# Choosing the tokens of each expert: running sums that begin anew in each row, and one comparison for sign and rank

### What does this kernel compute?

```python
x = x + attention(layernorm(x))            # x: 8 x 4096 x 512, linear attention
h = layernorm(x)
gate_logits = einsum('bnd,de->bne', h, gate_w)         # e = 8 experts
gates = sinkhorn(gate_logits)                          # 8 rounds
gate_values, routed_idx = top_k(swapaxes(gates, -2, -1), n // e)   # 512 tokens of each batch and expert
hard = gate_values > 0.5
out_e = routed(h, routed_idx) @ experts * gate_values  # the value is 1 or 0 here
out = zeros.at[routed_idx].set(out_e)                  # where several experts chose a token, the last one stands
x = x + out
```

### What was edited?

A mask of 128 x 1024 in float16, zero in the first element of each row of 32 and one elsewhere, is written by GpSimd into a tile that the attention has done with. Each scan runs in two halves with this mask as its multiplier, so that its sum begins anew in each row; the tile `prev` with the sums of the row before, and the subtractions of it, go. ScalarE's copy of the signs multiplies them by 8192. The sign plus the running sum of the equal gates is then compared with the limit in one operation, where before the gates above the limit, the equal ones and their rank each had one.

```diff
@@ -170,7 +170,8 @@
         cnt = sb("cnt", [P, 2], F16)
         need1 = sb("need1", [P, 2], F32)
         spread = sb("spread", [P, 2 * P], F32)
-        prev = sb("prev", [P, BX], F32)
+        row_mask = g_hi[:, :, :].rearrange("p c n -> p (c n)")[:, 0:KX // 2]
+        SIGN = 8192.0
         excl = sb("excl", [P, BX], F32)
         base_i = sb("base_i", [P, BX], I32)
         tile_i = sb("tile_i", [P, BX], I32)
@@ -585,6 +586,9 @@
                 pass
 
             pool.wait_ge(s_sq, K)
+            row_mask_r = row_mask.rearrange("p (r t) -> p r t", t=TB)
+            nc.gpsimd.memset(row_mask_r[:, :, 0:1], 0.0)
+            nc.gpsimd.memset(row_mask_r[:, :, 1:TB], 1.0)
             nc.gpsimd.iota(iota_l, [[0, HT], [1, P]], base=0, channel_multiplier=0, **I).then_inc(s_const2, 1)
 
             def times_inverse_sums(r, h):
@@ -840,7 +844,7 @@
                 act.wait_ge(s_sgT, q + 1)
                 nc.scalar.activation(sign.rearrange("p (g r h u c) -> p g u h r c", g=2, h=4, u=2, c=HT // 4)[:, q // 2, q % 2],
                                      bank[1 + q][:, 0:w].rearrange("p (h r c) -> p h r c", h=4, c=HT // 4),
-                                     ACT.Copy).then_inc(s_sgc, 1)
+                                     ACT.Copy, scale=SIGN).then_inc(s_sgc, 1)
 
             for q in range(4):
                 g = q // 2
@@ -1220,15 +1224,16 @@
                 b = a.bitcast(F16)
                 return b[:, 0:KX], b[:, KX:2 * KX]
 
-            def starts(scan):
-
-                ends = rows2(scan)[:, :, TB - 1]
-                V.tensor_copy(prev[:, 1:BX], ends[:, 0:BX - 1])
-                chain(V.memset(prev[:, 0:1], 0.0))
-                chain(V.tensor_tensor(part[:, :], ends, prev[:, :], ALU.subtract))
-                V.engine_nop().then_inc(s_part, 1)
-
-            above, equal = lg16[:, 0:KX], lg16[:, KX:2 * KX]
+            def sums_in_rows(scan, a):
+
+                dve.wait_ge(s_const2, 5)
+                for h in range(2):
+                    c = slice(h * KX // 2, (h + 1) * KX // 2)
+                    ins = V.tensor_tensor_scan(scan[:, c], row_mask, a[:, c], 0.0, ALU.mult, ALU.add)
+                chain(ins)
+                V.tensor_copy(part[:, :], rows2(scan)[:, :, TB - 1]).then_inc(s_part, 1)
+
+            ranked, equal = lg16[:, 0:KX], lg16[:, KX:2 * KX]
             (prefix, low), (flag, chosen) = f16(Cw), f16(A)
 
             for j in range(X):
@@ -1238,15 +1243,11 @@
 
             dve.wait_ge(s_sgc, 4)
             chain(V.tensor_single_scalar(equal, sign, 0.0, ALU.is_equal))
-            chain(V.tensor_tensor_scan(prefix, one1[:, :].to_broadcast([P, KX]), equal, 0.0, ALU.mult, ALU.add))
-            starts(prefix)
-            V.tensor_single_scalar(above, sign, 0.0, ALU.is_lt)
-            chain(V.scalar_tensor_tensor(lim[:, :], prev[:, :], 1.0, need[:, :], ALU.add, ALU.add))
+            sums_in_rows(prefix, equal)
+            V.tensor_tensor(ranked, sign, prefix, ALU.add)
             dve.wait_ge(s_sum, 2 * ROUNDS + 1)
-            chain(V.tensor_tensor(lim[:, :], lim[:, :], total, ALU.subtract))
-            chain(V.tensor_tensor(rows2(low), rows2(prefix), of_row(lim[:, :]), ALU.is_lt))
-            chain(V.tensor_tensor(low, low, equal, ALU.mult))
-            chain(V.tensor_tensor(chosen, above, low, ALU.add))
+            chain(V.scalar_tensor_tensor(lim[:, :], need[:, :], 1.0, total, ALU.add, ALU.subtract))
+            chain(V.tensor_tensor(rows2(chosen), rows2(ranked), of_row(lim[:, :]), ALU.is_lt))
 
 
             chain(V.tensor_tensor(chosen, chosen, flag, ALU.mult))
@@ -1267,8 +1268,7 @@
             chain(ins)
 
 
-            chain(V.tensor_tensor_scan(prefix, one1[:, :].to_broadcast([P, KX]), active, 0.0, ALU.mult, ALU.add))
-            starts(prefix)
+            sums_in_rows(prefix, active)
             dve.wait_ge(s_sum, 2 * ROUNDS + 2)
             counts = bank[0][:, BX:2 * BX].rearrange("p (b j) -> p j b", b=B)
 
@@ -1296,9 +1296,8 @@
             V.tensor_copy(tile_f[:, :], tile_i[:, :])
 
             chain(V.tensor_tensor(xb(off_f), xb(off_i), win_x[:, :].unsqueeze(2).to_broadcast([P, X, B]), ALU.add))
-            chain(V.tensor_tensor(lim[:, :], bank[0][:, 0:BX], prev[:, :], ALU.subtract))
-            chain(V.tensor_tensor(lim[:, :].rearrange("p (b j) -> p j b", b=B), lim[:, :].rearrange("p (b j) -> p j b", b=B),
-                                  xb(off_f), ALU.add))
+            chain(V.tensor_tensor(lim[:, :].rearrange("p (b j) -> p j b", b=B),
+                                  bank[0][:, 0:BX].rearrange("p (b j) -> p j b", b=B), xb(off_f), ALU.add))
 
             chain(V.tensor_tensor(xb(sel), xb(tile_f), mask[:, :].unsqueeze(2).to_broadcast([P, X, B]), ALU.mult))
             chain(V.tensor_reduce(dest[:, :], sel[:, :].rearrange("p (j b) -> p b j", j=X), AX.X, ALU.add))
```

### Where does the old version spend its time?

How to read it: one execution, slowest core, us unless ns; L and a number is a source line. 1 busy time by engine, 2 the same in 40 slices (tenths; PEclk the granted TensorE clock), 3 DMA queues, 4 the chain that set the end, 5 groups by cost and what they waited for, 6 DMA issues and landing times.

```text
span 1133.4 us, 26906 instructions
## 1 busy us (share of the span) xinstructions
PE 976.8 (86%) x7874; PEld 721.3 (64%) x7875; DVE 964.9 (85%) x2202; ACT 795.8 (70%) x2151; POOL 714.4 (63%) x1173
## 2 busy tenths in 40 slices
PE   7999999999999999999856754423599999999994
PEld 6989888888888889888422332303455555555552
DVE  4999999999999999999777788889777777777773
ACT  3559999899899989989864478705556556555552
POOL 7776668778787877878449940000156666676664
PEclk9999999999999999999978865556989999999998
DMA  5546777777677777776483100000145545455441
GB/s 173 158 141 227 254 243 246 243 251 259 236 257 244 250 248 249 257 241 229 199 341 111 37 1 0 1 0 1 31 139 166 168 166 165 160 176 164 169 148 42
DMA packets 59325, 192.45 MB, mean 170 GB/s; under 512 B 10462, under 2 KB 10462, under 8 KB 59232
## 3 DMA queue, kind: packets, MB, share of 16 engines
q1 hardware_dynamic: 42912, 143.30, 36.8%
q0 software_dynamic: 16320, 47.98, 12.9%
HBM read 103.43 MB, written 93.32 MB: 174 GB/s over the span
## 4 chain that ended last, share of the span: by engine, by line
PE 55%; DVE 15%; issue 12%; POOL 10%; ACT 4%; DVEq 1%; POOLq 1%; DMA 1%; SPq 0%; ACTq 0%
PE bank L1453 8%; PE q_banks L1467 6%; PE q_banks L1469 6%; PE q_banks L1468 6%; PE bank L1491 4%; PE q_banks L1491 4%; POOL big L638 3%; POOL qT L603 2%; PE bank L1671 2%; PE q_banks L1693 2%; PE q_banks L1694 2%; PE q_banks L1695 2%; PE bank L1695 2%; PE bank L1693 2%; PE bank L1694 2%
## 5 line engine op out<-in xcount | busy, mean ns | idle before, releaser
L1467 PE MATMUL q_banks<-w_hi,y_pair 128*128 128x200 f16 x1024 | 258.0, 252 | 1.2 <-DVE y_pair L965 1.1
L1468 PE MATMUL q_banks<-w_lo,y_pair 128*128 128x200 f16 x1024 | 258.0, 252 | 0.0
L1469 PE MATMUL q_banks<-w_hi,y_pair 128*128 128x200 f16 x1024 | 258.0, 252 | 0.0
L638 POOL DMA_INDIRECT big<-out_dram,idx_g x104 | 106.6, 1025 | 173.1 <-issue 170.9
L701 ACT ACTIVATE squares<-big,mvx 128x512 f16<-128x512 f32 x256 | 183.7, 724 | 13.2 <-DVE big L976 12.9
L965 DVE TENSOR_TENSOR y_pair<-bank,y_pair 128x512 f16<-128x512 f32 x256 | 175.0, 684 | 19.3 <-ACT y_pair L694 18.7
L694 ACT ACTIVATE y_pair<-bank 128x512 f16<-128x512 f32 x256 | 153.0, 597 | 50.4 <-PE bank L1453 49.7
L1453 PE MATMUL bank<-ident,y 128*128 128x128 f32 x1024 | 155.2, 275 | 1.6 <-POOL y L477 1.3
L1453 PEld LDWEIGHTS bank<-ident,y 128*128 128x128 f32 x1024 | 126.1, 141 | 47.2 <-POOL y L477 3.2
L955 DVE BATCH_NORM_STATS2 stats<-big 128x6 f32<-128x512 f32 x220 | 150.0, 683 | 0.0
L629 POOL DMA_INDIRECT out_dram<-big,idx_s x100 | 102.1, 1021 | 71.8 <-issue 69.6
(11 more groups left out here) (300 smaller groups left out, 2635.9 us busy)
## 6 DMA issues: line engine op xcount, KB each, us to landing
big<-in_L_attn_x_dram SPq DMA_DIRECT2D x128, 512.0 KB, 4.3
out_dram<-big SPq DMA_DIRECT2D x128, 512.0 KB, 2.9
big<-in_L_ffn_experts_dram SPq DMA_DIRECT2D x8, 1024.0 KB, 5.4
big<-out_dram,idx_g POOLq DMA_INDIRECT x104, 3.4
out_dram<-big,idx_s POOLq DMA_INDIRECT x100, 2.8
big<-in_L_attn_wo_dram SPq DMA_DIRECT2D x2, 128.0 KB, 2.8
big<-in_L_attn_wq_dram SPq DMA_DIRECT2D x1, 128.0 KB, 2.6
big<-in_L_attn_wk_dram SPq DMA_DIRECT2D x1, 128.0 KB, 2.8
```

The costliest lines, as they stand in the source:

```text
L638: pool.indirect_dma_start(xg[:, j], None, rows, bass.IndirectOffsetOnAxis(ap=idx_g[:, j:j + 1], axis=0), bounds_check=B * N - 1, oob_is_er ...
L1467: nc.tensor.matmul(o, y_hi[:, k % 4, f], w_hi[:, c, w], start=c == 0, stop=False)
L1468: nc.tensor.matmul(o, y_hi[:, k % 4, f], w_lo[:, c, w], start=False, stop=False)
L1469: ins = nc.tensor.matmul(o, y_lo[:, k % 4, f], w_hi[:, c, w], start=False, stop=c == CH - 1)
```

### What were the times without the change?

| what | value |
|---|---|
| median of 3 runs | 1133.95 us (1132.69 to 1135.32) |
| the profiled execution: its time, its span | 1135.13 us, 1133.4 us |
| busy: PE, DVE, ACT, POOL | 976.8, 964.9, 795.8, 714.4 us |
| chain that ended last, 700 to 800 us: L1241, L1270, L1247, L1311 | 4.4%, 4.4%, 2.3%, 2.3% |
| chain that ended last, 700 to 800 us: issue | 16.2% |
| IOTA of L588 on POOL, 128 x 2048 f16 | 580.06 us, 1.92 us |

### Faster or slower?

New time over old: 0.9965, so close to no change.

With the change the kernel takes 1129.97 us (median of 6 runs, 1128.45 to 1131.34) against 1134.0 us of the kernel before (6 runs, 1132.69 to 1135.32). The ratio is 0.9965, its 95% interval 0.9955 to 0.9975: faster by 4.0 us, with the interval reaching from 2.8 to 5.1 us. The time lies in the stated range.

A forecast was written before the change was run, and what follows sets the result against it. VectorE working alone between the limit search and the first gather was taken to bound the kernel. Savings of 2.9 + 0.37 + 0.33 less 0.2 made 3.4 us, giving 1130.6 us, range 1128.8 to 1132.6 us.

The forecast's parts named there:

- VectorE alone sets the pace here: Between the search for the limits and the gather of the first rows: time taken from VectorE's chain returns at the end.
- First pass: From the first small copy after the scan to the product with the flags: 7.04 us become 4.15, so 2.9 go.
- TensorE's sum of the row ends: In the first marking of gates: it has the 1.2 us of VectorE's addition to hide in.
- ScalarE's scale on the signs: In ScalarE's copy of the signs, which runs anyway: multiplying there is free.
- Second pass: At the token counting: row ends ready at 758.52 instead of 758.89 us, the sum follows directly, so 0.37 us go.
- The subtraction of the sums of the row before: In the token counting: subtracting the row starts goes, 0.23 us and its gap, 0.33 us in all.
- The two scans: VectorE's running sums, 4.42 us each: halving adds some 0.1 us each for the second start, 0.2 us in all.
- The rival that was feared most: In each scan: a real tensor as multiplier costs a third cycle per element, 2.2 us more, giving 1135 us; no separate chance.
- The two fills that write the mask on GpSimd: On GpSimd ahead of a 2.81 us wait: estimated at 1 to 1.3 us, they should vanish in that wait.

### Why was the prediction right, and where its terms were off?

The main cause is shown: the kernel became faster because VectorE's chain of operations between its first running sum over the signs and the sum that gives each token its place became 3.80 us shorter (28.96 to 25.16 us), and what comes behind moved up with it (366.56 us from there to the end before, 366.97 now, 365.7 to 367.0 in all six profiles). With 3.72 us of VectorE work put back into that chain (the comparison made twice, and one unused product) it was 28.89 us long and the kernel took 1133.26 us, ratio 0.9997 (0.9988 to 1.0006) to the kernel before, while without it the kernel took 1129.55 us in the same comparison. The two parts add up: the scan with its mask alone took 1.64 us from the chain (1131.92 us, ratio 0.9984), the single comparison alone 2.13 us (1131.48 us, ratio 0.9981).

Point by point:

- VectorE alone sets the pace here, and what leaves its chain comes back at the end. Right: the chain gives 3.80 us, the two comparisons of the whole kernel 4.0 and 4.45 us, with intervals that hold 3.80.
- First pass, in which the chosen gates are marked: forecast that 2.9 us go from the copy after the scan to the product with the flags. Measured 3.06 us (7.04 to 3.98). The term was 0.16 us too small because it counted the copy and the addition at their full durations, 0.21 and 1.22 us; as neither is waited for by its follower, the next operation began 0.13 and 1.13 us behind their starts.
- TensorE's sum of the row ends was to hide behind that addition, and ScalarE's scale on the signs to cost nothing. Both right: the sum began at 741.82 us and was done at 742.51 us, before the limit that reads it began at 742.81 us, and each of the four copies of the signs took 0.59 to 0.60 us with the scale and without.
- Second pass, in which the tokens are counted: forecast that 0.37 us go because TensorE's sum can begin earlier. Measured 0.49 us (1.91 to 1.42). Only the earlier end of the last small operation had been counted. The signal to TensorE had come from a separate empty instruction behind it, and now comes from the copy itself: TensorE's product began 0.18 us after the end of the subtraction before (758.89 to 759.07) and 0.06 us after the end of the copy now (754.64 to 754.70), which is the missing 0.12 us. The rows of TensorE, before and after:

```profile
759.07 0.69 PE L1628 MATMUL bank<-part,before 128*128 128x64 f32 x2 [15.46 <-DVEq L1229]
```

```profile
754.70 0.69 PE L1627 MATMUL bank<-part,before 128*128 128x64 f32 x2 [12.20 <-DVE part L1234]
```

- The subtraction of the sums of the row before, which is no longer needed: forecast 0.33 us. Measured 0.34 us (6.62 to 6.28).
- The two scans, forecast 0.2 us dearer in all for being cut into halves. Measured 0.09 us (4.53 to 4.58 and 4.53 to 4.57). The rival that was feared most, 2.2 us more in each scan because its multiplier is now a real tensor, did not come: 2048 elements took 4.47 us with the mask of float16 and 4.42 us with one broadcast value of float32, 2.18 and 2.16 ns for each. The Trainium skill says on the page "DVE: opcode table, instruction layouts, handler registers and perf-mode slots", section "6. Datapath and trigger behaviour", that the built-in scan sends each result back to an earlier stage and so runs at half throughput. The trace agrees in the cost: before the change the scan took 4.42 us, and the comparison with a limit broadcast along each row took 2.29 us for as many elements.
- The two fills that write the mask on GpSimd, forecast at 1 to 1.3 us and to vanish in the 2.81 us for which GpSimd waits ahead of its first product of the balancing. The cost was right and the vanishing missed by a little. They delayed the fill with counters behind them by 1.02 us (578.62 to 579.64) and did fit into the wait, but that wait shrank only by 0.83 us, to 1.98. The other 0.19 us reached the chain: from GpSimd's first operation after the attention to its first product there are 4.91 us in each of the four profiles with the mask, and 4.72 and 4.73 us in the two without. GpSimd's rows with the change:

```profile
578.62 0.24 POOL L590 MEMSET g_hi<- 128x32 f16 x1 [13.72 <-ACT squares L705]
578.68 1.00 POOL L591 MEMSET g_hi<- 128x992 f16 x1
579.64 1.92 POOL L592 IOTA squares<- 128x2048 f16 x1
583.53 4.65 POOL L598 TENSOR_TENSOR qT<-gates,inv 128x1024 f32<-128x1024 f32 x2 [1.98 <-DVE inv L1103]
```

  Of the 0.19 us, 0.17 stand on VectorE, in one small scaling, before and after:

```profile
582.56 0.39 DVE L1080 TENSOR_SCALAR work_a<-qT 128x256 f32<-128x256 f32 x1
```

```profile
581.14 0.56 DVE L1084 TENSOR_SCALAR work_a<-qT 128x256 f32<-128x256 f32 x1
```

  Before, GpSimd's fill with counters had ended at 581.98 us, ahead of this scaling; now it runs until 581.56 us and the scaling begins inside it, and takes 0.17 us more. All four profiles with the mask show 0.56 us, both without it 0.39 us. The Trainium skill, page "SBUF — State Buffer", section "SBUF: two separate sides", has VectorE, in a mode that uses two ports, and GpSimd share one pair of ports that the first one to start holds for its whole instruction. By that rule a scaling in such a mode would begin its work only at the fill's end, and the rows do not fit that as they stand: the scaling ends at 581.70 us, while 0.39 us from the fill's end would be 581.95. The spans of GpSimd are rough, and no row says in which mode the scaling ran. The lengthening goes with the overlap in all six profiles; by what means, and whether the tiles' new places have a part in it, no run separates.

Sum of what was measured: 3.80 us less 0.19 us, 3.6 us, for a forecast of 3.4. The misses were small and mostly to the same side. The remainder up to the 4.0 and 4.45 us of the medians lies inside the intervals, and no run assigns it; a small effect of the tiles' new places, as one tile is gone, is not excluded.

### What carries over to other kernels?

Where one engine works through a chain alone, price a change from start to start of the rows and not by durations: an operation that its follower does not wait for costs less than its duration (here 0.13 of 0.21 us), and a signal raised by the last useful operation arrives earlier than one from an empty instruction behind it (0.06 against 0.18 us). Look for a coding in which several marks become one number, as sign and rank did here, so that one comparison stands for a comparison, a mark, a product and a sum. Work moved into another engine's wait is not free for that reason alone: see what it pushes, and what then runs at the same time.

### What had not been expected of the hardware

A small VectorE scaling of 128 x 256 in float32 took 0.56 us with GpSimd's fill of 128 x 2048 running beside it and 0.39 us without, the same in four and two profiles. And the end of the attention, in which the change alters no operation and only the places of some tiles, scattered from 582.41 to 586.01 us by the start of the product behind it, in six profiles of five kernels; a single pair of profiles would have assigned 1.25 us of that to the change.
